# Summing the four bilinear corners in a deformable convolution: two plain additions instead of one strided reduction

### Which function is being tuned?

```python
def _bilinear_sample(inp, loc):          # loc: 9 taps for every pixel and group
    ...
    out = wa[..., None] * gather(y0i, x0i) + wb[..., None] * gather(y1i, x0i) \
        + wc[..., None] * gather(y0i, x1i) + wd[..., None] * gather(y1i, x1i)
    return out
...
for g in range(G):                       # G = 2 groups of Cg = 64 channels
    offsets = _conv_same(xi, off_w[g], off_b[g])
    loc = clip(grid + kg + offsets.reshape(B, H, W, K * K, 2))
    s = _bilinear_sample(xi, loc).reshape(B, H, W, K * K * Cg)
    s = _conv_same(s, dw_w[g], dw_b[g], groups=Kin)   # depthwise 3x3
    s = _conv_same(s, pw_w[g], pw_b[g])               # pointwise to 64
...
x = x + _L0_conv_ref(_gn(x), ...)        # layer 0
x = x + _L1_conv_ref(_gn(x), ...)        # layer 1
```

### Which lines change?

The reduction over four corners with a strided input (innermost stride 64 elements) is replaced by two additions. The first adds the second pair of corners of each entry to the first pair, in place in `got` (18 x 128 = 2304 elements of a partition); after a drain, the second adds the two quarters that are left and writes `sampled` (18 x 64 = 1152 elements). The wait for PE to have read the old `sampled` now stands ahead of the second addition only. The sum of the four products is taken in another order.

```diff
                     dve.drain()
+                    v.tensor_tensor(got[:, par, :, 0:2 * CG], got[:, par, :, 0:2 * CG],
+                                    got[:, par, :, 2 * CG:ENTRY], ALU.add)
+                    dve.drain()
                     if not (first and n < 2):
                         dve.wait_ge(s_T, W * b + COLS * i + n - 1)
                     else:
                         dve.wait_ge(s_T, W * b)
-                    v.tensor_reduce(out=sampled[:, par, :].rearrange("p (k c) -> p k c", c=CG),
-                                    in_=got[:, par, :, :].rearrange("p k (s c) -> p k c s", s=4),
-                                    axis=mybir.AxisListType.X, op=ALU.add).then_inc(s_smp, 1)
+                    v.tensor_tensor(sampled[:, par, :].rearrange("p (k c) -> p k c", c=CG),
+                                    got[:, par, :, 0:CG], got[:, par, :, CG:2 * CG], ALU.add).then_inc(s_smp, 1)
```

### Where does the old version spend its time?

One profiled execution on the slowest core, in us unless ns is written; L12 is line 12 of the kernel. 1 busy time (PEld: TensorE's weight loads), 2 busy tenths in 40 slices (PEclk: granted clock), 3 DMA queues, 4 the chain that ended last, 5 costly groups with the idle time before them and its releaser, 6 DMA issues. The chain is left out here.

```text
span 29267.0 us, 214604 instructions
## 1 busy us (share of the span) xinstructions
PE 20405.6 (70%) x59196; PEld 8202.6 (28%) x59196; DVE 22890.1 (78%) x12547; ACT 9741.2 (33%) x16393; POOL 20882.6 (71%) x15388
## 2 busy tenths in 40 slices
PE   2356655566556656666887888888888888788887
PEld 1122222222222222222333333333333333333333
DVE  1456655566556656667999999999999999999999
ACT  0000110011001100003555555555555555555555
POOL 0467766676667767776777777777777777777777
PEclk6677877788777877778999999999999999999999
DMA  1333433344334433332222222222222222222222
GB/s 57 89 106 115 130 116 105 107 130 124 105 105 121 129 110 111 110 111 82 77 74 78 74 77 76 76 76 76 76 77 75 77 76 76 76 77 76 76 76 71
DMA packets 1276912, 2673.93 MB, mean 91 GB/s; under 512 B 204656, under 2 KB 665472, under 8 KB 1275904
## 3 DMA queue, kind: packets, MB, share of 16 engines
q1 hardware_dynamic: 833536, 1454.23, 14.9%
q0 software_dynamic: 442368, 1208.55, 14.0%
HBM read 2452.00 MB, written 209.98 MB: 91 GB/s over the span
## 5 line engine op out<-in xcount | busy, mean ns | idle before, releaser
L1529 POOL TENSOR_TENSOR hc<-hc,cs 128x1024 f32<-128x1024 f32 x4096 | 9624.3, 2355 | 3586.8 <-DVE hc L1452 3563.0
L347 POOL DMA_INDIRECT got<-corners_scratch,icur x9216 | 8775.8, 952 | 4655.2 <-issue 3864.7
L1452 DVE TENSOR_TENSOR_SCAN hc<-decay,pB 128x1024 f32<-128x1024 f32 x4096 | 9359.2, 2285 | 133.8 <-issue 0.9
L1226 PE MATMUL pY<-hc,ident 128*128 128x512 f32 x14336 | 7410.8, 662 | 0.0
L1361 ACT ACTIVATE decay<-delta,nega 128x508 f32<-128x508 f32 x8192 | 5112.1, 707 | 1549.8 <-POOL delta L1515 1524.8
L1439 DVE TENSOR_TENSOR pB<-pB,du 128x1024 f32<-128x1024 f32 x4096 | 5044.3, 1232 | 241.1 <-POOL du L1519 107.9
L821 DVE TENSOR_TENSOR got<-got,pW 128x4608 f32<-128x4608 f32 x512 | 2534.1, 4950 | 2690.3 <-DMA got<-corners_scratch,icur 2681.2
L478 PE MATMUL pC<-st,wc 128*64 128x512 f32 x18432 | 4397.2, 620 | 0.0
L456 PE MATMUL pT<-ident,sampled 128*128 128x128 f32 x4608 | 968.1, 383 | 4685.8 <-DVE sampled L829 4685.8
L829 DVE TENSOR_REDUCE sampled<-got 128x1152 f32<-128x4608 f32 x512 | 4112.7, 8033 | 73.6 <-issue 15.3
L1226 PEld LDWEIGHTS pY<-hc,ident 128*128 128x128 f32 x14336 | 3103.1, 216 | 3578.2 <-issue 3364.9
(11 more groups left out here) (157 smaller groups left out, 12640.6 us busy)
## 6 DMA issues: line engine op xcount, KB each, us to landing
cs<-crows_scratch SPq DMA_DIRECT2D x2048, 512.0 KB, 3.6
got<-corners_scratch,icur POOLq DMA_INDIRECT x9216, 2.8
xs<-x SPq DMA_DIRECT2D x128, 512.0 KB, 6.2
corners_scratch<-xn SPq DMA_DIRECT2D x128, 512.0 KB
corners_scratch<-xn SPq DMA_DIRECT2D x128, 508.0 KB
xc<-x SPq DMA_DIRECT2D x128, 256.0 KB, 2.9
x_scratch<-yo SPq DMA_DIRECT2D x128, 256.0 KB, 3.0
xin<-x_scratch SPq DMA_DIRECT2D x128, 256.0 KB, 4.2
```

The source lines that it names most:

```text
L347: pool.indirect_dma_start(out=got[:, n % 2, gk, :], out_offset=None, in_=table, in_offset=bass.IndirectOffsetOnAxis(ap=icur[:, n * GK + gk ...
L1226: last = nc.tensor.matmul(pY[:, h, :], ident[:, :], hc[:, buf, h, n * TOK:(n + 1) * TOK], start=False, stop=(j == PAIRS - 1 and n == terms ...
L1452: nc.vector.tensor_tensor_scan(hc[:, buf, h, :], decay[:, j % DECAYS, h, :, :, :].rearrange("p n s w -> p (n s w)"), pB[:, 1 - held if h = ...
L1529: pool.tensor_tensor(hc[:, buf, h, :], hc[:, buf, h, :], cs[:, j % CS, :], ALU.mult).then_inc(s_mc if added else s_hc, 1)
```

### How long did it take before?

| | before |
|---|---|
| time, median of 3 runs | 29273.21 us (29272.66 to 29277.74) |
| the profiled execution, time and span | 29268.7 us, 29267.0 us |
| gathers of the convolution stage (first to last start) | 942.6 to 13435.5 us |
| busy share over the span: DVE, POOL, PE, ACT | 78%, 71%, 70%, 33% |
| of 7300 to 13100 us (convolution): POOL, PE, DVE busy | 4125.63, 3456.05, 3454.29 of 5800 us |
| granted clock of PE: 7300 to 13100 us, 13400 us to the end | 0.78, 0.92 |

### What was predicted before the run?

POOL's gathers were taken to bound the convolution stage, DVE only where POOL waits for a buffer. Gains of 400 (statistics halves), 170 (normalising halves) and 16 us (image ends) gave 590 us: 28680 us, range 28580 to 28800.

### Faster or slower?

The kernel now needs 0.71% more time.

| | before | after |
|---|---|---|
| time, median | 29274.39 us (29272.66 to 29277.74, 4 runs) | 29480.84 us (29479.12 to 29484.37, 4 runs) |
| ratio, 95% interval | | 1.0071 (1.0059 to 1.0083) |
| span of the profiled execution | 29267.0 us | 29482.6 us |
| DVE busy | 22890.1 us | 20802.6 us |
| POOL's gathers, busy and mean | 8775.8 us, 952 ns | 9723.4 us, 1055 ns |

The account below looks back on a forecast made before the run.

Parts of the forecast that it names:

- the right danger: Additions reading two inputs each slow POOL's writing of gathers: 0.1 us on each of 9216 costs 920 us, giving 29600 us.
- the weighting is such an operation too: Convolution stage: gathers beside the weighting keep their 1.25 us, offered as the argument against additions slowing gathers.
- the gathers bound the stage: Convolution stage: gathers start 1.25 us apart, 18 take 22.5 us a column, while DVE needs 13.0 us.
- The additions' cost: DVE's corner sum: additions cost 2.5 + 1.3 us, with a drain 3.9; DVE saves 4.1 us a column, 2100 in all.
- The gain behind POOL's waits: POOL's waits for DVE's buffers, 790.5 us in 259 waits: at most 713 us can be won, 590 us forecast.
- the image halves with statistics: POOL waits 8 to 10 us at every fourth column, about 440 us in three images; 400 us goes.
- those that normalise: Image halves that normalise: load and corner sum each come 4.1 us earlier, 8.2 us for some 21 waits, 170 us.

### Why was the prediction wrong?

The prediction was a gain of 590 us, to 28680 us, from shorter waits of POOL for DVE; the kernel went the other way, from 29274.39 to 29480.84 us.

**The main cause.** Both additions take both of their inputs from SBUF, and a gather (an indirect DMA with its index list in SBUF) that POOL starts while such a DVE operation runs isn't issued until 0.8 us after that operation's end. POOL's gathers set the pace of this stage, so each stretch goes into the time. Gather time rose from 8775.8 to 9723.4 us, 1.85 us a column on the mean of 512 columns, more than the 728.5 us that the shorter corner sum gave back. With a zero in PSUM, spread over the channels, as the second input of both additions (three of the four corners are left out), and nothing else in their sizes and order changed, gather time was 8767.2 us and the kernel took 28657.69 us, a ratio of 0.9786 (0.9770 to 0.9802) to the kernel before; with a second input spread in the same way but in SBUF, they were 9715.1 us and, in one run, 29475.61 us.

**The step that failed.** The prediction named the right danger, that additions with two inputs would slow POOL's gathers, 0.1 us on each of 9216 for a time of 29600 us; the gathers' mean went from 952 to 1055 ns. It then put this term at nothing, with the argument that the weighting is such an operation too and leaves the gathers at 1.25 us. It isn't: the code keeps the weights `pW` in PSUM, so the weighting has one input in SBUF. When the kernel before was run with `pW` in SBUF and nothing else changed, one gather took 4.5 to 5.7 us in place of 0.95 in 508 of the 512 columns, and the kernel 30621.13 us in one run.

**What the trace of before showed already.** DVE has other operations with two inputs in SBUF, such as the normalisation of `xs` with `rows`; both lie there. The timeline of the kernel before, beside one of them:

```profile
9206.06 0.95 POOL L347 DMA_INDIRECT got<-corners_scratch,icur  x1 [0.30 <-issue]
9206.47 1.22 DVE L762 TENSOR_TENSOR xs<-xs,rows 128x1024 f32<-128x1024 f32 x1 [23.17 <-DMA xs<-x]
9207.31 1.20 POOL L347 DMA_INDIRECT got<-corners_scratch,icur  x1 [0.30 <-issue]
...
9208.00 1.28 DVE L770 TENSOR_TENSOR xn<-xs,rows 128x512 f32<-128x512 f32 x2
9208.82 1.29 POOL L347 DMA_INDIRECT got<-corners_scratch,icur  x1 [0.30 <-issue]
```

The gathers that start during these take 1.20 and 1.29 us, not 0.95, and the longest of the 9216 gathers of this kernel, 1.99 us, stands beside such an operation too. Here was the right comparison for the additions, at a length of 1.2 us; the weighting was the wrong one.

In the Trainium skill, the page "SBUF — State Buffer", section "Who interferes with whom", says that a DVE instruction with two SBUF inputs contends with a GpSimd instruction that reads SBUF, since its second input comes through the read interface that the two share, and that on trn2 `tensor_reduce` never contends. By that rule these additions would hold back gathers, if POOL reads their index list from SBUF, and the old reduction would not; the traces agree, with gathers of 2.41 us beside the first addition and 0.95 us beside the reduction. The section also infers that descriptor generation needs the write interface, while `tensor_tensor` takes only the read interface of the shared pair, and so doesn't stall a DMA. For plain loads issued by POOL a run agrees (536 ns at the median, 695 ns at most, with both additions in the kernel); for gathers the measurement decides otherwise.

**The other steps.**
- That the gathers bound the stage was right, and it is why the loss shows in full: 219.0 us more until the last gather starts, 215.6 us in the span.
- The additions' cost was right: 2.56 and 1.36 us were measured for the 2.5 and 1.3 forecast, and DVE's busy time fell by 2087.5 us for the 2100 forecast.
- The gain behind POOL's waits was right in kind, and near in size. With the additions' second input in PSUM, POOL's wait for DVE fell from 790.5 to 149.6 us and the kernel gained 29282.10 - 28657.69 = 624 us, for the 590 forecast. Its two main parts hold as well: in the image halves with statistics the wait fell from 440.2 to 16.8 us, by 423 us for the 400 forecast, and in those that normalise from 316.5 to 132.5 us, by 184 us for the 170 forecast. In the changed kernel the wait goes altogether, since slower gathers give DVE more time; that hides part of the loss.

**How large a stretch is.** In the changed kernel a gather starts during either addition in 508 of the 512 columns, and in every one of them it ends 0.81 to 0.84 us after that addition. With the weights in SBUF the same holds of the weighting, in 508 columns. So a stretch is the operation's length, less the time from its start to the gather's, less 0.13 us. A gather that follows the start of that weighting (4.96 us) by 1.03 us is stretched by 3.80 us, one that follows by 0.18 us by 4.65.

For the first addition that distance lies anywhere from 0.01 to 1.24 us, 0.80 on the mean, and 2.56 - 0.80 - 0.13 = 1.63 us is what a gather loses on the mean of the 508 columns; in a column with a distance of 0.96 us it loses 1.46 us. The second addition starts 0.15 us after the first has ended, and the next gather 1.1 us after it (0.81, and the gap of 0.30), so the distance is 0.98 us on the mean and the loss 0.25 us. With the first addition alone, and a strided reduction over the two halves behind it, gather time was 9595.9 us, 820 above before, or 1.60 us a column. The second is cheap here because it stands behind the first; what it would cost without it was not run.

### What carries over to other kernels?

Before a DVE operation with one input is replaced by a shorter one with two, look at where the inputs lie: with both in SBUF, it held back the gathers that GpSimd issues, here by the operation's length less 0.13 us and less the time by which the gather starts after it (0.80 us on the mean for the first addition), and where the gathers set the pace that is lost time. To judge such an operation from a profile, take one whose operands lie in the same memories, not one of the same name and shape, and read the lengths of the other engine's instructions beside it. An operand that can live in PSUM, as the weights do here, is worth keeping there: moving them to SBUF cost 1344 us in one run.

### What did the runs show of the hardware that was not expected?

- Gathers are held back, plain loads were not: a plain load of 128 fixed entries of the same size, issued by POOL, took 0.54 us of POOL at the median, and at most 0.56 us when it started during an addition, against 0.95 us and a gap of 0.30 for a gather. Whether it is the reading of the index list that waits was not seen by itself.
- A gather that was already under way when a first addition began was not stretched: it took 0.94 to 0.96 us in the changed kernel.
- A strided reduction over two elements (the kernel with the first addition alone) took 2.58 us for 2304 inputs (1.12 ns each), as an addition of 2304 elements did (2.56 us), while the one over four took 8.03 us for 4608 (1.74 ns each).
- A spread input in SBUF, one number for 64 or 128 channels, holds POOL back as much as a dense one: 9715.1 against 9723.4 us of gather time.
